# Scores of two heads from opposite halves of the TensorE rows, with the softmax denominators inverted on their own

## The diff under test

Batches now alternate from head to head. The transposed scores run 27 heads behind the scores instead of 16; 27 is odd, so the two products of one place belong to different batches and read different halves of the rows, and their column halves are issued in turn. The maxima of both batches are transposed once in a tile, and their rows are stored from the sync queue. Both batches' sums are copied out of PSUM once in a tile; the denominators are read back alone as 128 x 32 numbers, inverted, written to DRAM and read back spread over the numerators' layout. What follows the sums (the addition to x, statistics, routing) comes one step later, and there is one step more (`LAST = NT + 5`).

```diff
-ORDER = (0, 2, 4, 6, 1, 3, 5, 7)
+ORDER = ((0, 4, 2, 6, 1, 5, 3, 7), (2, 6, 0, 4, 3, 7, 1, 5))
+LAG = 27
...
-    att_raw = nc.dram_tensor("att_raw", [NB, P, L], F32, kind="Internal").ap()
+    att_raw = nc.dram_tensor("att_raw", [NT, 2, P, L], F32, kind="Internal").ap()
+    rden_dram = nc.dram_tensor("rden_dram", [NB * HEADS, L], F32, kind="Internal").ap()
...
-        nd = work[:, 6144:7168].rearrange("p (s two l) -> p s two l", s=2, two=2)
+        nat = work[:, 6144:6656].rearrange("p (s l) -> p s l", s=2)
+        rdb = work[:, 6656:6912]
+        den = work[:, 6912:6976].rearrange("p (s i) -> p s i", s=2)
...
-            def sums_out(u, b):
-
-                n = 2 * u + b
-                sp.wait_ge(S["o_copied"], n + 1)
-                sp.dma_start(att_raw[n], osb[:, b]).then_inc(o_out[b], 16)
-
-            def sums_in(u, b):
+            def max_rows(u):
+
+                slot = u % 4
+                sp.wait_ge(S["m_T_copied"], u + 1)
+                for b in range(2):
+                    lo = 64 * b + MROW
+                    sp.dma_start(stk[lo:lo + MB_PARTS, slot, 0], mT[32 * b:32 * (b + 1)]).then_inc(mrow_in[slot], 16)
+
+            def sums_out(u):
+
+                sp.wait_ge(S["o_copied"], u + 1)
+                sp.dma_start(att_raw[u].rearrange("b p l -> p b l"), osb.rearrange("p (b l) -> p b l", b=2)).then_inc(o_out, 16)
+
+            def sums_in(u):
 
                 r = u % 2
-                sp.wait_ge(o_out[b], 16 * (u + 1))
+                sp.wait_ge(o_out, 16 * (u + 1))
                 if u >= 2:
                     sp.wait_ge(S["x1_ready"], u - 1)
-                src = att_raw[2 * u + b].rearrange("(h two d) l -> two d h l", two=2, d=DH)
-                for two in range(2):
-                    sp.dma_start(nd[64 * b:64 * (b + 1), r, two], src[two]).then_inc(nd_in[r], 16)
+                raw = att_raw[u].rearrange("b (h x) l -> x (b h) l", x=2 * DH)
+                sp.dma_start(den[:, r], raw[DH].rearrange("a (s i) -> a s i", s=DH)).then_inc(nd_in[r], 16)
+                for b in range(2):
+                    sp.dma_start(nat[64 * b:64 * (b + 1), r], raw[0:DH, HEADS * b:HEADS * (b + 1)]).then_inc(nd_in[r], 16)
+
+            def reciprocals_out(u):
+
+                sp.wait_ge(S["recip"], u + 1)
+                to = rden_dram[PAIRS * u:PAIRS * (u + 1)].rearrange("a (s i) -> (a s) i", s=DH)
+                sp.dma_start(to, den[:, u % 2]).then_inc(S["rd_out"], 16)
+
+            def reciprocals_in(u):
+
+                sp.wait_ge(S["rd_out"], 16 * (u + 1))
+                if u >= 1:
+                    sp.wait_ge(S["x1_ready"], u)
+                for b in range(2):
+                    src = rden_dram[PAIRS * u + HEADS * b:PAIRS * u + HEADS * (b + 1)].unsqueeze(0).to_broadcast([DH, HEADS, L])
+                    sp.dma_start(rdb[64 * b:64 * (b + 1)], src).then_inc(rdb_in, 16)
 
             def body(s):
...
+                if s.on(3):
+                    sums_in(t - 3)
+                if s.on(1):
+                    max_rows(t - 1)
+                if s.on(3):
+                    reciprocals_out(t - 3)
+                if s.on(-1):
+                    if t == -1:
+                        sp.wait_ge(S["stacks_set"], 2)
+                    stack_load(t + 1, 0)
+                if s.on(3):
+                    reciprocals_in(t - 3)
+                if s.on(-1):
+                    stack_load(t + 1, 1)
...
-                if s.on(2):
-
-                    u, uh, r = s.tile(2)
-                    pool.wait_ge(S["recip"], u + 1)
+                if s.on(3):
+
+                    u, uh, r = s.tile(3)
+                    pool.wait_ge(nd_in[r], 48 * (uh + 1))
+                    pool.wait_ge(rdb_in, 32 * (u + 1))
                     link = chain(pool, S["x1_link"], 1, u)
-                    link(nc.gpsimd.tensor_tensor(nd[:, r, 0], nd[:, r, 0], nd[:, r, 1], ALU.mult))
-                    nc.gpsimd.tensor_tensor(xs[:, u], xs[:, u], nd[:, r, 0], ALU.add).then_inc(S["x1_ready"], 1)
+                    link(nc.gpsimd.tensor_tensor(nat[:, r], nat[:, r], rdb[:], ALU.mult))
+                    nc.gpsimd.tensor_tensor(xs[:, u], xs[:, u], nat[:, r], ALU.add).then_inc(S["x1_ready"], 1)
...
-                for b in range(2):
-                    for j in range(HEADS):
-                        if s.on(1):
-
-                            u = s.tile(1)[0]
-                            n = PAIRS * u + HEADS * b + j
+                if True:
+                    for at in range(PAIRS):
+                        t = s.tile(0)[0]
+                        n = PAIRS * t + at - LAG
+                        if 0 <= n < PAIRS * NT:
+
                             act_e.wait_ge(S["scores_T"], n + 1)
-
-                            wait(act_e, s, S["pv_ready"], 2 * (2 * u + b - 1) + j // 4 + 1)
-                            nc.scalar.activation(prob[:, j], ST[j % 2][:], ACT.Exp, scale=SCALE).then_inc(S["exp_ready"], 1)
-                        at = HEADS * b + j
+                            if n >= HEADS:
+                                act_e.wait_ge(S["pv_ready"], n // 4 - 1)
+                            nc.scalar.activation(prob[:, n % HEADS], ST[n % 2][:], ACT.Exp, scale=SCALE).then_inc(S["exp_ready"], 1)
...
+                        if at == 14 and s.on(2):
+
+                            u = s.tile(2)[0]
+                            act_e.wait_ge(S["pv_ready"], 4 * (u + 1))
+                            if u >= 1:
+                                act_e.wait_ge(o_out, 16 * u)
+                            nc.scalar.copy(osb[:], PV[:]).then_inc(S["o_copied"], 1)
...
+                    if s.on(3) and at == 4:
+                        u, uh, r = s.tile(3)
+                        dve.wait_ge(nd_in[r], 48 * (uh + 1))
+                        nc.vector.reciprocal(den[:, r], den[:, r]).then_inc(S["recip"], 1)
...
-            def value_product(s, n, lag, b, quad, c):
-
-
-                u, uh, r = s.tile(lag)
+            def value_product(k, c):
+
+                u = k // 4
                 if c == 0:
-                    pe.wait_ge(S["exp_ready"], HEADS * n + 4 * quad + 4)
-                    if quad == 0:
-                        wait(pe, s, S["o_copied"], n)
+                    pe.wait_ge(S["exp_ready"], 4 * (k + 1))
+                    if k % 4 == 0:
+                        if u >= 1:
+                            pe.wait_ge(S["o_copied"], u)
                         pe.wait_ge(S["v_T_copied"], u + 1)
-                for jj in range(4):
-                    j = 4 * quad + jj
-                    at = 4 * DH * (HEADS * b + ORDER[j]) - 2 * DH * quad
-                    ins = nc.tensor.matmul(PV[32 * jj:32 * jj + 4 * DH, 0:L],
-                                           vt_flat[:, r, c, at:at + 4 * DH], prob[:, j, c * L:(c + 1) * L],
-                                           start=(quad == 0 and c == 0), stop=(quad == 1 and c == 1))
+                for n in range(4 * k, 4 * (k + 1)):
+                    u, i, b, h = unit(n)
+                    strip, odd = divmod(h, 2)
+                    at = 4 * DH * (HEADS * b + h) - 2 * DH * odd
+                    ins = nc.tensor.matmul(PV[32 * strip:32 * (strip + 1), b * L:(b + 1) * L],
+                                           vt_flat[:, u % 2, c, at:at + 4 * DH], prob[:, n % HEADS, c * L:(c + 1) * L],
+                                           start=(k % 4 == 0 and c == 0), stop=(k % 4 == 3 and c == 1))
                 if c == 1:
                     ins.then_inc(S["pv_ready"], 1)
+
+            def score_T(n, c):
+
+                u, i, b, h = unit(n)
+                lo = 64 * b
+                return nc.tensor.matmul(ST[n % 2][:, c * L:(c + 1) * L], stk[lo:lo + 64, u % 4, 1, h, c * P:(c + 1) * P],
+                                        stk[lo:lo + 64, u % 4, 0, h], start=True, stop=True)
+
+            def score(g, c):
+
+                u, i, b, h = unit(g)
+                lo = 64 * b
+                return nc.tensor.matmul(S1[g % 2][:, c * L:(c + 1) * L], stk[lo:lo + MROW, u % 4, 0, h, c * P:(c + 1) * P],
+                                        stk[lo:lo + MROW, u % 4, 1, h], start=True, stop=True)
 
             def body(s):
                 t = s.tile(0)[0]
                 for at in range(PAIRS):
-                    b, j = divmod(at, HEADS)
-                    if s.on(1):
-
-                        u = s.tile(1)[0]
-                        slot, lo = u % 4, 64 * b
-                        n = PAIRS * u + at
-                        if j == 0:
-                            pe.wait_ge(mrow_in[slot], 16 * (2 * (u // 4) + b + 1))
-                        wait(pe, s, S["exp_ready"], n - 1)
-                        for c in range(2):
-                            ins = nc.tensor.matmul(ST[j % 2][:, c * L:(c + 1) * L],
-                                                   stk[lo:lo + 64, slot, 1, ORDER[j], c * P:(c + 1) * P],
```

(168 more changed lines are left out.)

73 lines of the change are left out of this document (31 added, 42 removed).

## What the kernel has to compute

```python
x = x + tanh(g_xattn) * xattn(layernorm(x), ctx, ctx, gamma)
x = x + tanh(g_ffn) * moe(layernorm(x), ...)

def xattn(q, k, v, gamma):        # x and ctx: (32, 64, 256) f32
    # 8 heads split the 64 channels: 8 channels each; 256 x 256 scores per head
    qk = einsum('bhdq,bhdl->bhql', qh, kh) / sqrt(8)
    sm = softmax(qk, axis=-1)
    return gamma * einsum('bhql,bhdl->bhdq', sm, vh)

def moe(x):                       # 2048 rows of 256
    logits = x @ router_weight.T + router_bias       # 16 experts
    top_val, top_idx = top_k(logits, 4); top_val = softmax(top_val)
    gate, up = split(x @ gate_up_proj[e] + bias)     # 256 -> 512
    y = ((clip(up) + 1) * min(gate, 7) * sigmoid(1.702 * gate)) @ down_proj[e] + bias
    return weighted sum of the 4 chosen experts
```

## Where the time went without the edit

| | us |
|---|---|
| median of 3 | 730.36 |
| lowest, highest | 725.78, 735.9 |
| profiled execution, own time | 738.63 |
| its span | 736.8 |
| PE busy | 626.8 (85%) |
| DVE busy | 492.8 (67%) |
| ACT busy | 279.6 (38%) |
| POOL busy | 247.7 (34%) |
| PE share of the chain that ended last | 79% |

### Profiler output for the unedited kernel

One profiled execution on the slowest core, in us unless ns is written; L12 is line 12 of the kernel. 1 busy time (PEld: TensorE's weight loads), 2 busy tenths in 40 slices (PEclk: granted clock), 3 DMA queues, 4 the chain that ended last, 5 costly groups with the idle time before them and its releaser, 6 DMA issues.

```text
span 736.8 us, 13208 instructions
## 1 busy us (share of the span) xinstructions
PE 626.8 (85%) x3204; PEld 301.1 (41%) x3205; DVE 492.8 (67%) x1275; ACT 279.6 (38%) x658; POOL 247.7 (34%) x363
## 2 busy tenths in 40 slices
PE   0799999998999999999999716999999999999900
PEld 0233333433343343334343202666666665666500
DVE  3755666577656665775665444888787877787758
ACT  2255444445444444445444502333333333333300
POOL 8211234235433443443423531233333333333300
PEclk9999999997555555555555857999999999999965
DMA  3654644244424333431443442322222222232079
GB/s 87 184 152 114 181 126 132 71 142 135 121 64 144 111 104 102 125 124 59 138 136 114 171 176 69 90 87 84 75 86 82 87 73 84 75 95 80 22 244 325
DMA packets 84890, 86.04 MB, mean 117 GB/s; under 512 B 11609, under 2 KB 75120, under 8 KB 84848
## 3 DMA queue, kind: packets, MB, share of 16 engines
q1 hardware_dynamic: 76896, 67.95, 31.4%
q0 software_dynamic: 6864, 17.32, 6.6%
q10 hardware_dynamic: 1088, 0.26, 0.2%
HBM read 46.68 MB, written 27.93 MB: 101 GB/s over the span
## 4 chain that ended last, share of the span: by engine, by line
PE 79%; DVE 7%; DMA 4%; issue 3%; SPq 3%; ACT 2%; POOL 1%; DVEq 0%; POOLq 0%; ACTq 0%
PE bank L964 18%; PE bank L857 16%; PE bank L876 15%; PE bank L887 11%; PE bank L983 9%; DVE xs L831 3%; PE bank L974 2%; PE bank L993 2%; SPq L289 2%; PE bank L927 2%; ACT work L540 2%; PE bank L903 1%; PE bank L919 1%; DVE seen L653 1%; DMA area<-yd 1%
## 5 line engine op out<-in xcount | busy, mean ns | idle before, releaser
L691 DVE TENSOR_REDUCE mx<-bank 128x2 f32<-128x512 f32 x256 | 175.1, 688 | 133.9 <-PE bank L887 130.0
L540 ACT ACTIVATE work<-bank 128x512 f32<-128x512 f32 x256 | 151.6, 600 | 199.6 <-PE bank L876 198.9
L964 PE MATMUL bank<-wgu,work 128*128 x316 | 152.1, 604 | 2.0 <-ACT work L607 1.5
L887 PE MATMUL bank<-area 62*128 62x256 bf16 x512 | 140.1, 409 | 9.3 <-DMA area<-work 7.5
L876 PE MATMUL bank<-area 64*128 64x256 bf16 x512 | 132.4, 394 | 6.4 <-ACT work L540 6.1
L515 POOL DMA_INDIRECT yd<-work,idxc x79 | 77.3, 978 | 179.9 <-DVE work L814 158.0
L857 PE MATMUL bank<-work 128*32 128x256 f32 x1024 | 134.6, 613 | 0.5 <-ACT work L540 0.5
L876 PEld LDWEIGHTS bank<-area 64*128 64x128 bf16 x512 | 36.4, 112 | 125.1 <-ACT work L540 95.1
L983 PE MATMUL bank<-wdn,work 128*128 x316 | 81.7, 381 | 2.0 <-ACT work L619 2.0
L887 PEld LDWEIGHTS bank<-area 62*128 62x128 bf16 x512 | 61.8, 140 | 46.3 <-DVE mx L691 13.8
L461 POOL DMA_INDIRECT xd<-pay,slots x64 | 64.7, 1012 | 33.6 <-DVE slots L671 21.5
(11 more groups left out here) (135 smaller groups left out, 587.1 us busy)
## 6 DMA issues: line engine op xcount, KB each, us to landing
area<-work SPq DMA_DIRECT2D x192, 64.0 KB, 2.3
work<-xd SPq DMA_DIRECT2D x79, 136.0 KB, 2.1
wgu<-in_L_ffn_gate_up_proj SPq DMA_DIRECT2D x16, 512.0 KB
area<-yd SPq DMA_DIRECT2D x16, 512.0 KB, 8.3
wdn<-in_L_ffn_down_proj SPq DMA_DIRECT2D x16, 256.0 KB
att_raw<-area SPq DMA_DIRECT2D x32, 128.0 KB, 1.7
work<-att_raw SPq DMA_DIRECT2D x64, 64.0 KB
area<-_L_ffn_gate_up_proj_bias SPq DMA_DIRECT2D x8, 512.0 KB, 5.1
```

The costliest lines, as they stand in the source:

```text
L540: nc.scalar.activation(prob[:, j], ST[j % 2][:], ACT.Exp, scale=SCALE).then_inc(S["exp_ready"], 1)
L691: nc.vector.tensor_reduce(mx[:, b, 2 * h:2 * h + 2], S1[j % 2][:].rearrange("p (c l) -> p c l", c=2), AX.X, ALU.max).then_inc(S["max_ready ...
L887: ins = nc.tensor.matmul(S1[j % 2][:, c * L:(c + 1) * L], stk[lo:lo + MROW, slot, 0, ORDER[j], c * P:(c + 1) * P], stk[lo:lo + MROW, slot, ...
L964: ins = nc.tensor.matmul(GU[slot % 2][:], xT[:, slot % 2, c * P:(c + 1) * P], wgu[:, e, c], start=(c == 0), stop=(c == HC - 1))
```

## Measured

Run time went down by 4.0%.

| | before | after |
|---|---|---|
| median, us | 731.43 | 701.05 |
| lowest, highest | 725.78, 735.9 | 699.93, 703.96 |
| profiled execution, own time | 738.63 | 700.79 |
| ratio, 95% interval | | 0.9595 (0.9521 to 0.9669) |

The account below looks back on a forecast made before the run. TensorE was taken to bound the attention steps; 4.6 us less a step, 74 us over 16 steps, and 12 us added at the end gave 730.4 - 74 + 12 = 668 us, range 628 to 708.

Parts of the forecast that it names:

- The feared case: Attention steps: the halves don't overlap or alternation costs its gain, step stays 24.85 us, longer tail remains, 742 us; slower 0.09.
- 6.4 us of overlap: Each tile step: two score products in opposite array halves overlap, giving back 0.40 us at each of 16 places.
- TensorE's waits for the maxima: Each step, places without a value product: with two banks TensorE waits about 0.45 us in four places, 1.8 us.
- the new way through DRAM: At the end: the reciprocals' extra way through DRAM and the later routing cost about 4 us.
- eleven more transposed heads: At the end: eleven more transposed heads have no scores beside them, some 8 us.
- a full clock for longer: Attention steps: if TensorE keeps full clock longer, VectorE bounds the step at 17 to 18 us, time near 630.

## Review

### Why the prediction was right in its way and wrong in its size

Right: TensorE bounded the attention steps, and the two score products overlap once they read opposite halves of the array's rows. They start within 0.03 us of each other; with the overlap alone undone (transposed scores 28 heads behind instead of 27, so both on the same half) they start 0.2 us apart. That run took 750.93 us, in one execution, against 701.05. Its step is 25.2 us long, as in the kernel before, and 21.2 us with the overlap: that is the gain. The rest of the change costs: with the overlap undone the last score products ended 10 us earlier than before the change (394.9 against 404.9), but what follows them took 20 us more. The feared case, that the halves don't overlap and the kernel ends at 742 us, was near what that run measured.

Wrong: 62 us were forecast, 30 were measured. Of the 32 us between, some 7 are that the profiled execution before (738.63 us) was slower than its median (731.43), from which the forecast subtracted. The two other parts are these.

*The step, 15 us.* The forecast took 6.4 us of overlap off a step, put 1.8 back for TensorE's waits for the maxima, and found 4.6 us a step, 74 in all. A step fell from 25.2 to 21.2 us, 4.0 less, and the last score products ended 58.7 us earlier (346.2 against 404.9), 15 short of the 74. What took the rest wasn't what the forecast named: with every maximum over half of the scores the kernel took 698.64 us, 2.4 less, and its step was 21.5 us. **The main cause of the missing half is the sync queue**, the in-order list of SyncE's DMA issues and waits. The forecast counted the new way through DRAM at the end alone, with 4 us, and put it at nothing within a step. The change puts the store of the attention sums directly behind 768 KB of expert weights, and the next step of the queue begins by waiting for it: 4.3 us a step. Behind that wait stand the denominators, for which VectorE waits 2.1 us a step before it can take the next maximum, and the twelve loads of the queries and keys that open the next step on TensorE. From store to store the queue takes 21.5 us, which is the step: 15.1 of issuing, 4.7 of waiting for the store. With only the weight loads moved behind the reading back of the sums the step was 19.4 us, the last score products ended another 28.5 us earlier (317.8), and the kernel took 670.62 us. That this is within 3 us of the forecast's 668 is in part luck: its step was shorter than the forecast's 20.25 us, and its end longer. With six of the twelve query and key loads issued from ScalarE besides, it took 644.36. At the old pace the store held nothing up: with the overlap undone, it landed in 2.5 us from the same place in the queue, since the queue first waited for ScalarE's copy while the weights were moved. The faster TensorE made the collision. Whether the weights delay the store by standing before it or by filling the DMA engines (96% busy while it was under way in one step) stays open.

*The end, 8 us.* The forecast added 12 us for eleven more transposed heads and a longer way through DRAM. From the first product of the step that ends the scores to the last one of the routing it was 34.8 us before (404.92 to 439.67) and 55.0 after (346.2 to 401.2): 20 more. With the weight loads moved it was 50.1 us (317.75 to 367.82), so 15 of the 20 us come with the heads and the longer way, which were mis-sized by 3, and 5 with the clock. The windows of the transposed scores that have no scores beside them show the clock (the third number from the end, as a share of 2.4 GHz, so that 0.50 is the level of 1.2 GHz). The kernel before, sixteen heads:

```profile
405.00:417.00 12.00, 10.25 (x105) 3.77 (x105) 5.99 (x22) 8.95 (x19) 6.37 (x9) 1.00 0.44 151
```

The changed kernel, 27 heads:

```profile
346.00:379.00 33.00, 30.30 (x183) 8.86 (x183) 8.01 (x39) 16.52 (x33) 11.95 (x16) 0.50 0.34 114
```

With the weight loads moved, 27 heads, the last of which is done by 339 us:

```profile
318.00:343.00 25.00, 19.94 (x199) 7.27 (x197) 6.78 (x38) 16.55 (x33) 10.95 (x13) 1.00 0.41 132
```

At the granted clock of 1.00 sixteen heads took 12 us and 27 took 21; at 0.50 the 27 took 32. At full clock that is 0.7 to 0.8 us a head, which is what the forecast had taken. The heads lost 11 us to the clock; at the last product of the routing 5 of them were left. Why half was granted there, and full in the others, no run settles.

The forecast also said that a full clock for longer would make VectorE the bound, with a step of 17 to 18 us and a time near 630. The clock did come up, to 0.64 from 0.50 between 210 and 245 us and to 0.84 with the moved loads, but the queue held the step, so it bought little. No run had VectorE as its bound: half the work in each maximum gained 2 us in the changed kernel and 4 with the moved loads, and in the shortest step, 18.5 us, VectorE was busy 66% of the time.

### What to carry to other kernels

When the bounding engine is made faster, walk through every other in-order queue for one step at the new pace, the one that issues DMAs included: add up its issuing (0.63 to 0.72 us for each of a dozen 64 KB loads here) and its waits, and compare the sum with the new step. A store that something waits for doesn't belong right behind a large load that nobody waits for soon; moving two lines was worth 30 us here, as much as the whole change. The same holds for a wait: with the store alone issued from ScalarE, the queue stood 4.4 us a step before a copy of the maxima, with the next step's loads behind it. And a wait for a DMA that is put into an engine's stream holds all its later work, so its round trip has to be over by then.

### What the runs showed that was not expected

Between 88 and 112 us the granted clock of the kernel before reads 1.00, yet TensorE's instructions take there what they take at 0.50: the eight of a value product hold the array for 1.01 us at 98.13 us as they do at 262.62 us, and for 0.57 us at 405.38, where 1.00 is granted as well. The granted clock of a stretch doesn't by itself tell the pace; the distance from one start to the next does.
